# Twelve clips on GpSimd and four on VectorE, eleven absolute sums on VectorE, the norm's power ahead of the gated bias, and a new order of loads

## What was changed

Twelve of the 16 clips go to GpSimd and four stay on VectorE, which also does the rounding of those four; ScalarE rounds the other twelve. Eleven absolute sums go to VectorE and five stay on ScalarE, at other places of the steps. The totals stand later in TensorE's order, with parts of the next layer's work (`wt`, `out_`, `v_`) moved around them. GpSimd makes the norm's power ahead of the gated bias. The gates come as one row, are spread over the partitions by a small matmul near the start, and go through tanh there. The loads are put in another order. Line numbers behind the functions are those of the kernel before.

```diff
 CHUNKS = 2 * D * F // (P * F)
-ABS_ON_ACT = 12
+ROUNDED_ON_ACT, ABS_ON_ACT = 12, (0, 2, 4, 6, 14)
 UP = CHUNKS // 2
...
         gates = sb("gates", [P, 4], F32)
+        gates_row = sb("gates_row", [1, 4], F32)
         half_neg = sb("half_neg", [P, 2], F32)
...
-        SC, QHB, QHB2, QBB, QRB, QDB, PVB, TOTB, OUTB = (0, 1), 2, 7, 3, 3, 5, 2, (3, 2), 7
+        SC, QHB, QHB2, QBB, QRB, QDB, PVB, TOTB, OUTB = (0, 1), 2, 7, 3, 3, 5, 2, (4, 3), 7
         TRB = (0, 1, 6)
...
         const_made, gates_done, identb_made = sem("const_made"), sem("gates_done"), sem("identb_made")
+        gates_spread, dve_rounded, dve_terned = sem("gates_spread"), sem("w_rounded_on_vector"), sem("terned_on_vector")
         kv_mul, kv_roped, kv_turned, kv_out, kvT_high, kvT_low, kvn_high, kvn_low = [
...
             load_qrkr(0)
+            for n, g in (("g_xattn", 0), ("g_ffn", 2)):
+                sp.dma_start(gates_row[:, g:g + 2], w[n]).then_inc(gates_in, 16)
             load_wq(1)
...
             load_qrkr(1)
-            load_ffn(0, 0, 3)
+            load_ffn(0, 0, 1)
             load_wq(2)
-            load_ffn(0, 3, 4)
-            for n, g in (("g_xattn", 0), ("g_ffn", 2)):
-                sp.dma_start(gates[:, g:g + 2], w[n].to_broadcast([P, 2])).then_inc(gates_in, 16)
+            load_ffn(0, 1, 3)
             load_kcq(2)
             load_wo(0)
+            load_ffn(0, 3, 4)
             load_qrkr(2)
...
             load_qrkr(3)
-            load_ffn(0, 6, 8)
+            load_ffn(0, 6, 7)
             load_kckv(2)
...
             load_qrkr(4)
+            load_ffn(0, 7, 8)
             load_kckv(3)
...
             load_wo(3)
-            load_wq(4)
             load_kcq(6)
-            sp.wait_ge(rope_mul, QK * GROUPS)
-            sp.dma_start(b2[0:S], w["b2"].to_broadcast([S, D])).then_inc(b2_in, 16)
             load_qrkr(6)
...
                              .to_broadcast([S, F // 2])).then_inc(b1_in, 16)
+            sp.wait_ge(rope_mul, QK * GROUPS)
+            sp.dma_start(b2[0:S], w["b2"].to_broadcast([S, D])).then_inc(b2_in, 16)
             load_kcq(7)
+            load_wq(4)
             load_qrkr(7)
...
             load_ffn(1, 0, 2)
-            sp.wait_ge(terned, 2 * CHUNKS)
+            sp.wait_ge(terned, ROUNDED_ON_ACT)
+            sp.wait_ge(dve_terned, 2 * CHUNKS - ROUNDED_ON_ACT)
             load_ffn(1, 6, 8)
...
                 loaded(pe, qrkr_in, G)
+                if G == GROUPS + 1:
+                    pe.wait_ge(inv_made, 2)
                 for pair in range(HG // 2):
...
                     pe.wait_ge(kvn_low, 1)
-                if G == GROUPS - 1:
-                    pe.wait_ge(inv_made, 2)
                 for c in range(LC):
...
                 pe.wait_ge(summed, g + 1)
-                if g == 0:
-                    pe.wait_ge(rope_mul, QK * 2 + 1)
+                pe.wait_ge(*((lat_out, 2), (wt_out, 1))[g])
                 pe.wait_ge(const_made, 2)
...
                     qb(n, 0)
+                if last_of_0:
+                    wt(GROUPS)
                 scores(G, 3)
-                if last_of_0:
-                    total(1)
                 if queries and ly == 0:
...
                 if last_of_0:
-                    wt(GROUPS)
+                    out_(G - 1, (2,))
+                    v_(GROUPS)
                 if G in (GROUPS, 2 * GROUPS - 1):
...
                 turn(G)
-                if G == 1:
-                    total(0)
+                if last_of_0:
+                    total(1)
                 if before and queries:
                     out_(G - 1, (1,))
-                if last_of_0:
-                    v_(GROUPS)
                 pv(G)
...
                     qr_(n)
-                if last_of_0:
-                    out_(G - 1, (2,))
                 if ly == 0:
...
                     qd_(n)
+                if G == 1:
+                    total(0)
                 if G == 0:
...
                     pe.wait_ge(hqT_out, i + 1)
-                    pe.wait_ge(terned, 2 * (UP + i + 1))
+                    pe.wait_ge(terned, min(2 * (UP + i + 1), ROUNDED_ON_ACT))
+                    if i >= 2:
+                        pe.wait_ge(dve_terned, 2 * (UP + i + 1) - ROUNDED_ON_ACT)
                 for f in range(4 * i, 4 * i + 4):
...
             keep_warm(WARM_ROPE, QHB)
+            pe.wait_ge(gates_in, 32)
+            nc.tensor.matmul(ps[:, QHB, 0:4], ones[0:1, :], gates_row[:, :], start=True,
+                             stop=True).then_inc(gates_spread, 1)
             qr_(0)
...
             qd_(0)
+            pe.wait_ge(gates_done, 1)
             qh(1, (0, 1))
...
                 act.wait_ge(ffn_in[n], 16)
-                if i >= 2:
-                    act.wait_ge(absed, i - 1)
-                nc.scalar.activation(abs_out[:, i % 2, :], raw(n)[:, half], ACT.Abs,
+                k = ABS_ON_ACT.index(i)
+                if k >= 2:
+                    act.wait_ge(absed, k - 1)
+                nc.scalar.activation(abs_out[:, k % 2, :], raw(n)[:, half], ACT.Abs,
                                      accum_out=asum[:, i:i + 1]).then_inc(absed, 1)
...
                 n, half, g = weights_of(i)
-                if i % (2 * UP) == 0:
-                    act.wait_ge(inv_made, g + 1)
+                act.wait_ge(inv_made, g + 1)
                 nc.scalar.activation(whole(n)[:, half], raw(n)[:, half], ACT.Copy,
...
                 exp(G, 3)
-                more(2)
                 if last_of_0:
                     take_wt(GROUPS)
+                more(2)
                 if queries and ly == 1:
...
                     take_turned(G, c)
-                more(3)
                 if last_of_0:
                     take_v(GROUPS)
+                more(3)
                 act.wait_ge(pv_done, G + 1)
...
                                      scale=1.0 / P_SCALE).then_inc(pv_out, 1)
+                if last_of_0:
+                    more(5)
                 if queries and ly == 0:
...
                                  ACT.Copy).then_inc(qh_out, 1)
+            act.wait_ge(gates_spread, 1)
+            nc.scalar.activation(gates[:, :], ps[:, QHB, 0:4], ACT.Tanh).then_inc(gates_done, 1)
             take_qr(0)
...
             take_qd(0)
-            step(0, [[], []] + spread(absolute, 0, 0, 2, 3))
-            step(1, spread(absolute, 5, 1, 1, 1, 0) + [[(round_, 0), (absolute, 8), (absolute, 9)]])
-            act.wait_ge(gates_in, 32)
-            nc.scalar.activation(gates[:, :], gates[:, :], ACT.Tanh).then_inc(gates_done, 1)
-            step(2, [[(kv_high, False), (round_, 1)], [(round_, 2)], [], [(absolute, 10), (absolute, 11)],
-                     [(round_, 3), (round_, 4), (round_, 5)]])
-            step(3, spread(round_, 6, 1, 1, 0, 2, 2))
-            round_(12)
+            step(0, [[], [], [], [(absolute, 0)], [(absolute, 2)]])
+            step(1, [[(absolute, 4)], [], [], [(absolute, 6)], [(round_, 0)]])
+            step(2, [[(kv_high, False), (round_, 1)], [(round_, 2)], [], [(round_, 3)],
+                     [(round_, 4), (round_, 5), (round_, 6)]])
+            step(3, [[], [], [(absolute, 14)], [(round_, 7)], [(round_, 9), (round_, 10), (round_, 11)],
+                     [(round_, 8)]])
...
             take_v(GROUPS + 1)
-            round_(13)
             take_wt(GROUPS + 2)
-            round_(14)
             act.wait_ge(xqT_done, 1)
...
             take_wt(GROUPS + 3)
-            round_(15)
...
             def sum_abs(g):
-                dve.wait_ge(absed, (2 * UP, ABS_ON_ACT)[g])
-                if g == 1:
-                    dve.wait_ge(absed_dve, 2 * CHUNKS - ABS_ON_ACT)
+                on_act = sum(i < 2 * UP * (g + 1) for i in ABS_ON_ACT)
+                dve.wait_ge(absed, on_act)
+                dve.wait_ge(absed_dve, 2 * UP * (g + 1) - on_act)
                 nc.vector.reduce_sum(asum2[:, g:g + 1], asum[:, 2 * g * UP:2 * (g + 1) * UP],
...
+            def round_(i):
+
+                n, half, g = weights_of(i)
+                nc.vector.tensor_scalar(whole(n)[:, half], raw(n)[:, half], winv[:, g:g + 1], None,
+                                        ALU.mult).then_inc(dve_rounded, 1)
+
             def ternary(i):
...
                 n, half, _ = weights_of(i)
-                dve.wait_ge(rounded, i + 1)
+                dve.wait_ge(dve_rounded, i + 1 - ROUNDED_ON_ACT)
+                dve.wait_ge(terned, i - 3)
                 nc.vector.tensor_scalar(tern(n)[:, half], whole(n)[:, half], 1.0, -1.0, ALU.min,
-                                        ALU.max).then_inc(terned, 1)
+                                        ALU.max).then_inc(dve_terned, 1)
...
             qd_low(0)
-            step(0, [[], [], [], [], [(qd_low, 1)], []])
-            step(1, [[], [], [(sum_abs, 0)], [(inverse, 0)], [(qd_low, 2)], []])
-            step(2, [[(ternary, 0)], [(kv_low, False)], [(ternary, 1)], [(ternary, 2)],
-                     [(absolute, 12), (absolute, 13), (qd_low, 3), (ternary, 3), (absolute, 14),
```

(45 more changed lines are left out.)

## The computation

```python
def _weight_quant(w):
    scale = jnp.clip(jnp.mean(jnp.abs(w)), EPS_W)
    return jnp.clip(jnp.round(w / scale), -1, 1) * scale

def _bitlinear(x, w, b):
    xn = _layer_norm(x)
    xq = _activation_quant(xn)
    wq = _weight_quant(w)
    return jnp.einsum('bsd,fd->bsf', xq, wq) + b

x = x + tanh(g_xattn[0]) * L0_xattn(layernorm(x), ctx, ...)   # x: 112 x 512 per core
x = x + tanh(g_ffn[0]) * bitlinear(gelu(bitlinear(layernorm(x), w1, b1)), w2, b2)
x = x + tanh(g_xattn[1]) * L1_xattn(layernorm(x), ctx, ...)
x = x + tanh(g_ffn[1]) * L1_ffn(layernorm(x), W0, bias0, W1, bias1)
```

## Baseline

| what | value |
|---|---|
| median of 3 runs | 219.71 us |
| profiled execution, slowest core | 218.88 us |
| its span in the trace | 217.1 us (cores: 212.3 to 217.1) |
| TensorE busy | 194.9 us, 90% of the span |
| VectorE busy | 124.2 us, 57% |
| ScalarE busy | 120.2 us, 55% |
| GpSimd busy | 15.7 us, 7% |
| loads | 49.54 MB, mean 228 GB/s |
| stretch 52 to 75 us | TensorE busy 22.80 of 23 us, DMA share 1.00 |
| stretch 75 to 99 us | TensorE busy 20.77 of 24 us, DMA share 0.86 |
| TensorE's wait for the first quantised x | 2.2 us |

### One profiled run, no edit

One profiled execution on the slowest core, in us unless ns is written; L12 is line 12 of the kernel. 1 busy time (PEld: TensorE's weight loads), 2 busy tenths in 40 slices (PEclk: granted clock), 3 DMA queues, 4 the chain that ended last, 5 costly groups with the idle time before them and its releaser, 6 DMA issues.

```text
span 217.1 us, 3777 instructions; the slowest of 8 cores (212.3 to 217.1 us)
## 1 busy us (share of the span) xinstructions
PE 194.9 (90%) x1518; PEld 156.7 (72%) x1518; DVE 124.2 (57%) x282; ACT 120.2 (55%) x239; POOL 15.7 (7%) x23
## 2 busy tenths in 40 slices
PE   8498999749999998599879788999999999998994
PEld 7397897738678773376647668986878876767983
DVE  1109383326324967845786855077987886926603
ACT  2010357963379558665946671258777597563810
POOL 1005004000400040001120100000000000000000
PEclk9759999996999999889979999999999999999999
DMA  4999999499999999939999979998602405010001
GB/s 96 247 339 320 326 347 317 153 336 336 318 352 342 325 343 352 363 95 246 282 340 279 328 257 326 319 326 349 242 0 62 183 0 196 8 34 0 3 3 42
DMA packets 10416, 49.54 MB, mean 228 GB/s; under 512 B 1552, under 2 KB 2160, under 8 KB 6432
## 3 DMA queue, kind: packets, MB, share of 16 engines
q1 hardware_dynamic: 10400, 49.31, 69.5%
HBM read 49.08 MB, written 0.23 MB: 227 GB/s over the span
## 4 chain that ended last, share of the span: by engine, by line
PE 35%; issue 31%; DMA 16%; DVE 9%; SPq 3%; ACT 3%; POOL 1%; POOLq 0%; DVEq 0%
DMA kcq<-in_kcq 13%; PE ps L590 5%; PE ps L429 4%; DMA wq<-in_wq 4%; PE ps L444 3%; PE ps L780 3%; PE ps L768 3%; PE ps L725 2%; PE ps L559 2%; PE ps L544 2%; PE ps L487 2%; SPq L340 2%; PE ps L473 2%; PE ps L576 1%; DVE stat L1252 1%
## 5 line engine op out<-in xcount | busy, mean ns | idle before, releaser
L429 PE MATMUL ps<-xnT,wq 128*128 128x112 f32 x256 | 34.6, 290 | 3.7 <-DMA wq<-in_wq 3.3
L429 PEld LDWEIGHTS ps<-xnT,wq 128*128 128x128 f32 x256 | 33.2, 205 | 5.0 <-DMA wq<-in_wq 3.9
L590 PE MATMUL ps<-wo,lat 128*112 128x384 f32 (+2 forms) x104 | 31.4, 434 | 0.2 <-ACT lat L803 0.2
L796 ACT ACTIVATE prob<-ps,mxn 112x375 f32<-112x375 f32 x32 | 18.2, 570 | 17.4 <-DVE mxn L1058 17.3
L1058 DVE TENSOR_REDUCE mxn<-ps 112x1 f32<-112x375 f32 x32 | 17.2, 546 | 17.0 <-PE ps L535 16.6
L535 PE MATMUL ps<-kvT,qd 128*112 128x375 f16 x96 | 20.8, 328 | 1.8 <-ACT prob L796 1.6
L590 PEld LDWEIGHTS ps<-wo,lat 128*112 128x112 f32 x104 | 15.9, 178 | 8.6 <-issue 2.4
L675 PE MATMUL ps<-ones 128*128 128x128 f32 x144 | 19.8, 297 | 1.0 <-POOL half_neg L1323 1.0
L1031 DVE SCALAR_TENSOR_TENSOR ffn<-ffn 128x512 f16<-128x512 f32 x32 | 20.2, 685 | 0.4
L675 PEld LDWEIGHTS ps<-ones 128*128 128x128 f32 x144 | 18.8, 211 | 1.3 <-POOL half_neg L1323 1.0
L1072 DVE TENSOR_TENSOR roped<-ps,ropeq 128x448 f32<-128x448 f32 (+1 forms) x30 | 13.7, 523 | 9.0 <-PE ps L457 8.8
(11 more groups left out here) (135 smaller groups left out, 277.0 us busy)
## 6 DMA issues: line engine op xcount, KB each, us to landing
ffn<-in_ffn SPq DMA_DIRECT2D x16, 1024.0 KB, 16.4
wo<-in_wo SPq DMA_DIRECT2D x8, 1024.0 KB, 13.0
wq<-in_wq SPq DMA_DIRECT2D x7, 1024.0 KB, 10.5
kcq<-in_kcq SPq DMA_DIRECT2D x8, 768.0 KB, 15.0
qrkr<-in_qrkr SPq DMA_DIRECT2D x4, 640.0 KB, 22.1
kckv<-in_kckv SPq DMA_DIRECT2D x8, 256.0 KB, 13.7
qrkr<-in_qrkr SPq DMA_DIRECT2D x4, 512.0 KB, 8.0
wq<-in_wq SPq DMA_DIRECT2D x4, 256.0 KB, 8.1
```

Of the source, the lines that this page charges most:

```text
L429: last = nc.tensor.matmul(ps[:, qh_bank(G, h), h * S:(h + 1) * S], wq[:, G % 2, h, c], xnT[:, c], start=(c == 0), stop=(c == DK - 1))
L590: last = nc.tensor.matmul(ps[0:S, bank, cols], lat[:, G % 2, h], wo[:, G % 2, h, cols], start=(first and h == 0), stop=(final and h == HG ...
L796: nc.scalar.activation(prob[0:S, h, :], ps[0:S, SC[h % 2], 0:L], ACT.Exp, bias=mxn[0:S, h:h + 1], accum_out=rsum[0:S, h:h + 1]).then_inc(e ...
```

## A guess before measuring

It took the kernel as bound by TensorE and what holds it up: the load queue in step 1, a softmax chain at layer 0's end. 219.7 - 4.2 - 2.0 + 0.4 = 213.9 us, range 211.0 to 217.5.

## Measured

The kernel now needs 3.2% less time.

The changed kernel took 212.77 us (median of 4 runs, 211.50 to 213.11) against 219.51 us (218.91 to 219.97) before it: a ratio of 0.9684, 95% interval 0.9636 to 0.9732. The profiled execution took 212.54 us.

A forecast was written before the change was run, and what follows sets the result against it.

The forecast's parts named there:

- the early half: Step 1's load queue: kcq lands about 5 us earlier, and TensorE's waits for wq and kcq both go, -4.2 us.
- the late half: End of layer 0, softmax chain from 81.8 us: clips leave, last absolute sums and total move later, -2.0 us.
- the two broadcast gate loads: Load queue ahead of step 1's kcq: their issue took 1.85 and 2.03 us and leaves the queue.
- clips go to GpSimd: Softmax chain at the end of layer 0: two VectorE clips (0.69, 0.60 us) leave it, part of the -2.0 us.
- GpSimd's clip, 1.4 us estimated, at most 2.7: Price of one 128x1024 clip on GpSimd, estimated from its tensor_scalar (0.694 us) and tensor_tensor (1.196 us) of smaller shapes.
- the rival of 5 us: GpSimd's converting clip costs some 5 us, residual update slips about 10 us, time about 223 us; slower was given 0.09.
- The residual, +0.4 us allowed: First residual update at 104.83 us: VectorE's clip 13 stands ahead of it and waits for GpSimd's tenth, +0.4 us.
- The norm's power on GpSimd: Norm-to-quantise chain after 104.8 us: GpSimd's power is not its last link, so TensorE's 2.2 us wait stays.

## Looking back

### Why the prediction was right, and where it was not

The forecast of 213.9 us (211.0 to 217.5) held: 212.77 us was measured. Its direction and the cause it gave for the early half stand; its reason for the late half doesn't, and two of its terms were too small.

The main cause of the shorter time is twofold. New places for the feed-forward chunks (1 MB each) in the queue of loads took TensorE's waits out of step 1: 20.0 to 18.0 us on the median core, 23.4 to 18.0 us on the core that had been the slowest. A new order of TensorE's own work, with sums and roundings placed to suit it, took step 3 from 24.35 us on the median core (24.3 to 27.3) to 20.26 us on every core. The residual behind it gave 1.25 us back.

**Early, -4.2 us counted for the waits for two weight loads, wq (1.1) and kcq (3.1).** The cause was right: with the loads of before put back in the changed kernel, step 1 rose from 18.0 to 19.9 us on the median core, and in the changed kernel no core waits for either load in step 1. The size fits in part by luck. Up to the end of step 1 the slowest core was 4.4 us earlier (62.1 to 57.7), but the slowest core after the change had begun 0.95 us later, and step 1 alone lost 5.4 us. The prediction priced the idle time only: behind the wait for kcq sixteen products took 3.54 us at a granted clock of 0.50, and after the change 1.93 us. It also took these waits for what every core has; the other seven waited 0.5 to 3.3 us in all, and putting the old loads back cost the changed kernel 1.5 us (214.3), not 4.2. And one step of it failed: it gave the two broadcast gate loads a part in kcq's delay. With the chunks back in their old order and the gates kept early, step 1 took 20.5 us; with the gates back as well, 19.9. The chunks explain the stage, and the gates nothing that shows.

**Late, -2.0 us counted because clips and sums leave the softmax chain and the total stands later.** The size was half of the 4.1 us measured, and the step "clips go to GpSimd" was mostly the wrong reason. With only TensorE's order changed in the kernel before, and every clip still on VectorE, step 3 fell to 22.0 us, that is by 2.35. TensorE's rows account for 2.33 of it: its waits went from 0.71 + 0.90 + 1.62 to 0.71 + 0.75 + 1.12 us (-0.65), and the products behind them, the total of the absolute sums, the next layer's wt product and the transposes, from 0.48 + 2.83 + 1.74 to 0.29 + 1.53 + 1.56 us (-1.67), for the granted clock no longer falls to 0.53 after the waits. That is the term the prediction lacked here too: it priced the idle time and not the slow products behind it. With all twelve clips put on VectorE in the changed kernel, step 3 rose by only 0.6 us, to 20.9, with one wait of 0.73 us. The 1.1 us left between 22.0 and 20.9 matches TensorE's 1.12 us wait for a copy behind two ScalarE roundings, which is gone after the change; no run took that wait out by itself, and none moved the absolute sums alone.

Nor do the parts add up one by one. With TensorE's old order in the changed kernel, TensorE waited 3.8 us for the total, since the last sums had been moved behind the softmax, and then ran at 0.50 of its clock; its undisturbed cores took 4.8 us longer. The moved sums are worth something only once the total stands behind the transposes.

**GpSimd's clip, 1.4 us estimated, at most 2.7.** It took 1.16 us on average and 1.04 where nothing delayed it, so the rival of 5 us, with its 223 us, did not come about. The Trainium skill (Trainium Architecture — The Big Picture, The five engines, in one table) calls GpSimd two times slower than VectorE on streaming elementwise work; here the same clip took 0.69 us on VectorE, a ratio of 1.5.

**The residual, +0.4 us allowed.** It measured +1.25 (4.34 to 5.59 us). The prediction saw the right spot, VectorE's clips near the update of x, but not the cost: it expected the second of these clips to wait for GpSimd's tenth. That one had ended at 96.26 us, before VectorE came to its second clip at 96.72. The cost was the length of the two clips, 1.22 and 1.52 us, where one takes 0.69 us with GpSimd idle. (The update at 104.83 us that it called the first is also the second; the first stood at 102.08 us.) With the two clips moved behind the quantisation the stage gave 1.22 us back (4.37 us); the time fell by 0.7 us, which is within the spread of the runs. What made the clips long stands in the last section. The norm's power on GpSimd was never the last link, as said: it ended at 101.31 us, and VectorE came to use it at 102.05.

**The sum.** -4.2, -2.0 and +0.4 came out as -4.4, -4.1 and +1.25 on the slowest core, and a step 2 that took 0.6 us longer makes up the rest of its 6.6 us. That the total was close is in part luck: the late saving and the residual's cost were both too small, and these errors went against each other.

### What to carry to other kernels

Where an engine waits beside a queue of independent work, put that work into the wait before taking instructions out of the chain it waits for: here the order of TensorE's products was worth 2.35 us of one stage, and twelve clips moved to another engine 0.6. Price a wait with the products behind it, which here ran at half the clock. Order loads by the time each is needed, and look at all cores, since the slowest one sets the time. Work moved to another place must have its consumer moved with it, and a price taken from a VectorE instruction that runs alone was a lower bound here once GpSimd worked beside it.

### What the runs showed of the hardware

VectorE's roundings and clips took longer here while GpSimd clipped. One line of VectorE's roundings (shortest, median and longest, in ns) in the changed kernel, and with GpSimd's clips taken away:

```profile
L1124 DVE TENSOR_SCALAR ffn<-ffn,stat x4: 740/1136/1528, 90.6 to 94.1; 128x1024 int32<-128x1024 f32 x4
```

```profile
L1124 DVE TENSOR_SCALAR ffn<-ffn,stat x4: 747/748/748, 90.3 to 92.3; 128x1024 int32<-128x1024 f32 x4
```

Some take 0.74 us as if alone, others up to 1.53: longer by 0.78 us, less than one GpSimd clip of 1.04. Single instructions of the two engines in the changed kernel, a rounding and a clip of VectorE, each below the GpSimd clip that was running when it began:

```profile
90.88 1.36 POOL L1348 TENSOR_SCALAR ffn<-ffn 128x1024 bf16<-128x1024 int32 x1 [8.66 <-ACT ffn L868]
91.25 1.53 DVE L1124 TENSOR_SCALAR ffn<-ffn,stat 128x1024 int32<-128x1024 f32 x1
95.22 1.04 POOL L1348 TENSOR_SCALAR ffn<-ffn 128x1024 bf16<-128x1024 int32 x1 [1.54 <-ACT ffn L868]
95.58 1.22 DVE L1132 TENSOR_SCALAR ffn<-ffn 128x1024 bf16<-128x1024 int32 x1
```

GpSimd's clips end at 92.24 and 96.26 us, VectorE's passes at 92.78 and 96.80, both 0.54 us later. GpSimd pays too: with VectorE's two clips moved away, its last three clips took 1.04 us each, and with them 1.04 to 1.47. The Trainium skill (SBUF — State Buffer, Who interferes with whom) says that the two engines share a pair of ports, which VectorE takes in some of its modes, open to a tensor_scalar among others, and that the instruction issued first then holds the pair to its end while the other is blocked. The trace agrees: the extra time comes in whole waits on some instructions and not as an even slowing of all.

TensorE's half clock after a wait cost more than half of what its order gained: 24 wt products took 2.83 us at 0.50 to 0.53 of the clock, after 1.6 us of waiting as after 3.8, and 1.53 us at the full one.
